# Attention of the fourth layer on one core: row maxima of two heads in one reduction, their three-part split on three engines, 18 heads ahead, and one transfer a side for nine pairs of parts

## What was changed

`AHEAD` goes from 16 to 18 heads. One reduction covers two banks, hence two heads; four banks hold scores of the first pass and two (before, three) those of the second. The split of the maxima goes over ScalarE (first part), VectorE (remainder) and GpSimd (second and third part); each part is sent once it is there. Nine pairs of parts (72 rows, before six pairs and 48 rows) are loaded by one transfer for queries and one for keys, where there were three each, and the parts lie in HBM in an order that allows it. The PV results of all four groups share one bank, and ScalarE copies each group by itself, 256 columns one head later, before 512 columns after every second group. GpSimd's order of work and the order of transfers on SyncE are altered to match.

```diff
 
-    ROWS, FILLED = 96, 48
+
+    ROWS, FILLED, AHEAD = 96, 72, 18
...
     def loaded(self, b, half):
-        return self.heads_in[b % 2][half].at(6 * (b // 2) + 5)
+        return self.heads_in[b % 2][half].at(2 * (b // 2) + 1)
...
     def load(self, b, half):
 
+
         sp, n = self.sync, self.n
-        cols = slice(half * self.HALF, (half + 1) * self.HALF)
-        for x, side, dst in ((0, PAIRS_Q, self.qs[b % 2]), (1, PAIRS_K, self.ks[b % 2])):
-            at = 0
-            for k in (3, 2, 1):
-                first = 8 * side[at]
-                if x == 0:
-                    src = n.parts[0][first:first + 8, b, cols].unsqueeze(0).broadcast_to((k, 8, self.HALF))
-                else:
-                    src = n.parts[1][0:8 * k, b, cols]
-                sp.dma_start(dst[8 * at:8 * (at + k), cols], src).then_inc(*self.heads_in[b % 2][half].up())
-                at += k
+        cols, got = slice(half * self.HALF, (half + 1) * self.HALF), self.heads_in[b % 2][half]
+        q, k = (n.parts[x][0:24, b, cols] for x in range(2))
+        sp.dma_start(self.qs[b % 2][0:72, cols], q.unsqueeze(1).broadcast_to((24, 3, self.HALF))).then_inc(*got.up())
+        sp.dma_start(self.ks[b % 2][0:72, cols], k.unsqueeze(0).broadcast_to((3, 24, self.HALF))).then_inc(*got.up())
 
     def pe_pass1(self, s, bank):
         n, pe, b, h = self.n, self.tensor, s // 16, s % 16
         q, k, ps = self.qs[b % 2], self.ks[b % 2], n.bank(bank)
         if h % 8 == 0:
             pe.wait_ge(*self.loaded(b, h // 8))
-        if s >= 2:
-            pe.wait_ge(*self.mx.at(s - 2))
         for r in range(2):
             ins = pe.matmul(ps[:, r * NS:(r + 1) * NS], q[0:self.ROWS, h * NS + r * 128:h * NS + r * 128 + 128],
                             k[0:self.ROWS, h * NS:(h + 1) * NS], start=True, stop=True)
         ins.then_inc(*self.pass1.up())
 
     def dve_pass1(self, s, bank):
+
         v, b, h = self.vector, s // 16, s % 16
         if b and h % 8 == 0:
             v.wait_ge(*self.mx_t.at(2 * (b - 1) + h // 8))
-        v.wait_ge(*self.pass1.at(s))
-        v.tensor_reduce(self.mxb[:, 2 * h:2 * h + 2], self.n.bank(bank).rearrange("p (r n) -> p r n", r=2), AX, ALU.max,
+        v.wait_ge(*self.pass1.at(s + 1))
+        v.tensor_reduce(self.mxb[:, 2 * h:2 * h + 4], self.n.bank(bank, 1024).rearrange("p (r n) -> p r n", r=4), AX, ALU.max,
                         negate=True).then_inc(*self.mx.up())
 
-    def pe_maxima(self, b, half, bank=5):
+    def pe_maxima(self, b, half, bank):
         pe = self.tensor
-        pe.wait_ge(*self.mx.at(16 * b + 8 * half + 7))
+        pe.wait_ge(*self.mx.at((16 * b + 8 * half + 7) // 2))
+        if b == 0 and half:
+            pe.wait_ge(*self.rest.at(0))
+        elif half:
+            pe.wait_ge(*self.ot.at(2 * (b - 1)))
+        elif b > 1:
+            pe.wait_ge(*self.otT.at(b - 2))
+        pe.transpose(self.n.bank(bank)[0:16, 0:128], self.mxb[:, 16 * half:16 * half + 16], self.c["ident"]).then_inc(*self.mx_t.up())
+
+    def act_maxima(self, b, half, bank):
+        a = self.scalar
         if b:
-            pe.wait_ge(*(self.ot.at(2 * (b - 1)) if half else self.out.at(b - 2) if b > 1 else self.mp.at(1)))
-        elif half:
-            pe.wait_ge(*self.mp.at(0))
-        pe.transpose(self.n.bank(bank)[0:16, 0:128], self.mxb[:, 16 * half:16 * half + 16], self.c["ident"]).then_inc(*self.mx_t.up())
-
-    def dve_maxima(self, b, half, bank=5):
-        v, D, mp, m = self.vector, self.D, self.mparts[half], self.n.bank(bank)[0:16, 0:128]
-        if b:
-            v.wait_ge(*self.max_loaded(b - 1, half))
-        v.wait_ge(*self.mx_t.at(2 * b + half))
-        v.tensor_copy(mp[:, 0, :], m).then_inc(*D.up())
-        v.wait_ge(*D.now())
-        v.tensor_tensor(self.resid, m, mp[:, 0, :], ALU.subtract).then_inc(*D.up())
-        v.wait_ge(*D.now())
-        v.tensor_copy(mp[:, 1, :], self.resid).then_inc(*D.up())
-        v.wait_ge(*D.now())
-        v.tensor_tensor(mp[:, 2, :], self.resid, mp[:, 1, :], ALU.subtract).then_inc(*self.mp.up())
+            a.wait_ge(*self.max_loaded(b - 1, half))
+        a.wait_ge(*self.mx_t.at(2 * b + half))
+        a.activation(self.mparts[half][:, 0, :], self.n.bank(bank)[0:16, 0:128], ACT.Copy).then_inc(*self.hi.up())
+
+    def dve_maxima(self, b, half, bank):
+        v, k = self.vector, 2 * b + half
+        if k:
+            v.wait_ge(*self.low.at(k - 1))
+        v.wait_ge(*self.hi.at(k))
+        v.tensor_tensor(self.resid, self.n.bank(bank)[0:16, 0:128], self.mparts[half][:, 0, :], ALU.subtract).then_inc(*self.rest.up())
+
+    def pool_maxima(self, b, half):
+        g, k, mp = self.gpsimd, 2 * b + half, self.mparts[half]
+        g.wait_ge(*self.rest.at(k))
+        g.tensor_copy(mp[:, 1, :], self.resid).then_inc(*self.mid.up())
+        g.wait_ge(*self.mid.at(k))
+        g.tensor_tensor(mp[:, 2, :], self.resid, mp[:, 1, :], ALU.subtract).then_inc(*self.low.up())
 
     def sp_maxima(self, b, half):
         sp = self.sync
-        sp.wait_ge(*self.mp.at(2 * b + half))
-        for q in range(3):
+        for q, part in enumerate((self.hi, self.mid, self.low)):
             r = self.ROWS + q
+            sp.wait_ge(*part.at(2 * b + half))
             sp.dma_start(self.qs[b % 2][r:r + 1, half * self.HALF:(half + 1) * self.HALF],
                          self.mparts[half][:, q, :]).then_inc(*self.max_in[b % 2][half].up())
 
...
     def put(self, e, u, q):
 
         n, j, x = self.n, u // 2, u % 2
+        to = n.parts[x].rearrange("(d q) b n -> q d b n" if x else "(q d) b n -> q d b n", q=3)[q]
         for bb in range(2):
-            e.dma_start(n.parts[x][8 * q:8 * q + 8, 2 * j + bb, :].rearrange("d (h n) -> h d n", h=16),
+            e.dma_start(to[:, 2 * j + bb, :].rearrange("d (h n) -> h d n", h=16),
                         self.three[u % 3][:, q, bb * NS:(bb + 1) * NS]).then_inc(*n.heads.put[u % 3].up())
 
...
             pe.wait_ge(*s)
         for s in range(128 + 9):
             b, hd = s // 16, s % 16
-            if s < 112:
-                h.pe_pass1(s + 16, s % 2)
+            p = s + h.AHEAD
+            if p < 128:
+                if p % 2 == 0:
+                    pe.wait_ge(*h.mx.at(p // 2 - 2))
+                h.pe_pass1(p, p % 4)
             if s < 128:
-                q, k, ps = h.qs[b % 2], h.ks[b % 2], bank(2 + s % 3)
+                q, k, ps = h.qs[b % 2], h.ks[b % 2], bank(4 + s % 2)
                 if hd % 8 == 0:
                     pe.wait_ge(*h.loaded(b, hd // 8))
                     pe.wait_ge(*h.max_loaded(b, hd // 8))
-                if s >= 3:
-                    pe.wait_ge(*h.exp.at(s - 3))
+                if s >= 2:
+                    pe.wait_ge(*h.exp.at(s - 2))
                 for kt in range(2):
                     ins = pe.matmul(ps[:, kt * NS:(kt + 1) * NS], k[0:h.ROWS + 3, hd * NS + kt * 128:hd * NS + kt * 128 + 128],
                                     q[0:h.ROWS + 3, hd * NS:(hd + 1) * NS], start=True, stop=True)
                 ins.then_inc(*h.pass2.up())
-            m = s - 1
-            if m >= 0 and m % 8 == 7 and m < 112:
-                h.pe_maxima(m // 16 + 1, m % 16 // 8)
+            if s % 8 == 7 and s < 112:
+                h.pe_maxima(b + 1, hd // 8, 7)
             m = s - 2
             if m >= 0 and m % 4 == 3 and m < 128:
                 mb, g4 = m // 16, m % 16 // 4
-                o = bank(6 + g4 // 2)[:, (g4 % 2) * NS:(g4 % 2 + 1) * NS]
+                o = bank(6)[:, (g4 % 2) * NS:(g4 % 2 + 1) * NS]
                 pe.wait_ge(*h.vals.at(mb))
-                if mb and g4 % 2 == 0:
-                    pe.wait_ge(*h.oT.at(2 * (mb - 1) + g4 // 2))
+                if m > 4:
+                    pe.wait_ge(*h.oT.at(m // 4 - 1))
+                if mb and g4 == 1:
+                    pe.wait_ge(*h.out.at(mb - 1))
                 pe.wait_ge(*h.exp.at(m))
                 for g in range(4):
                     u = (4 * g4 + g) % 8
             m = s - 4
             if m >= 0 and m % 8 == 7 and m < 128:
                 mb, half = m // 16, m % 16 // 8
-                pe.wait_ge(*h.oT.at(2 * mb + half))
+                pe.wait_ge(*h.oT.at(4 * mb + 2 * half + 1))
                 if mb < 7:
-                    pe.wait_ge(*h.mp.at(2 * (mb + 1) + half))
+                    pe.wait_ge(*h.rest.at(2 * (mb + 1) + half))
                 else:
-                    pe.wait_ge(*(h.ot.at(14) if half else h.out.at(6)))
+                    pe.wait_ge(*(h.ot.at(14) if half else h.otT.at(6)))
...
             if m >= 0 and m % 16 == 15:
                 pe.wait_ge(*h.ot.at(2 * (m // 16) + 1))
                 for r in range(2):
...
             m = s - 8
             if m >= 0 and m % 16 == 15:
                 pe.wait_ge(*h.otT.at(m // 16))
+                pe.wait_ge(*h.oT.at(min(4 * (m // 16 + 1), 31)))
                 for r in range(2):
```

(83 more changed lines are left out.)

1 line of the change is left out of this document (removed).

## The computation

```python
H, HD = 16, 8
def gated_attention(x, Wqkv, Wout, Wgate):
    b, l, d = x.shape
    qkv = (x @ Wqkv).reshape(b, l, 3, H, HD)
    q, k, v = [jnp.moveaxis(qkv[:, :, i], 1, 2) for i in range(3)]
    attn = jax.nn.softmax(jnp.einsum('bhqd,bhkd->bhqk', q, k) * HD ** (-0.5), axis=-1)
    out = jnp.einsum('bhqk,bhkd->bhqd', attn, v)
    out = jnp.moveaxis(out, 1, 2).reshape(b, l, d)
    return out @ Wout * jax.nn.sigmoid(x @ Wgate)
...
normed = layernorm(x, ln1_g, ln1_b)
attn_out = gated_attention(normed, Wqkv, Wout, Wgate)
blended = ls1 * ((1 - alpha) * ssm_out + alpha * attn_out)
```

## Baseline

| | before |
|---|---|
| time, median of 3 runs | 918.29 us (917.93 to 924.6) |
| profiled execution, its own time | 919.98 us |
| its span | 918.7 us |
| TensorE busy in the span | 680.9 us (74%) |
| VectorE busy | 601.0 us (65%) |
| ScalarE busy | 378.7 us (41%) |
| in 605 to 620 us (inside the attention): TensorE, VectorE, ScalarE, GpSimd busy | 14.48, 13.57, 11.29, 8.08 of 15.00 us |
| row maxima of a head (VectorE, 128x512 from PSUM) x128 | mean 682 ns |
| exponential of a head (ScalarE, 128x512) | mean 597 ns |

### Profiler output for the unedited kernel

One profiled execution on the slowest core, in us unless ns is written; L12 is line 12 of the kernel. 1 busy time (PEld: TensorE's weight loads), 2 busy tenths in 40 slices (PEclk: granted clock), 3 DMA queues, 4 the chain that ended last, 5 costly groups with the idle time before them and its releaser, 6 DMA issues. The chain is left out here.

```text
span 918.7 us, 14405 instructions
## 1 busy us (share of the span) xinstructions
PE 680.9 (74%) x4255; PEld 509.0 (55%) x4255; DVE 601.0 (65%) x1677; ACT 378.7 (41%) x925; POOL 286.0 (31%) x300
## 2 busy tenths in 40 slices
PE   4889957752678749525994978899895389979980
PEld 2889834742566638425883746566563345546650
DVE  5566658537779812187658556799884478865944
ACT  2100224542563323221452343677675045546752
POOL 2353125350000075400100000345531077774651
PEclk9989979775799969857997589899998589999996
DMA  9993001211100051217203541122210033225214
GB/s 283 226 253 127 1 9 50 54 50 46 46 1 1 1 46 20 63 45 314 116 1 75 132 124 38 47 81 78 66 41 2 5 82 83 79 64 150 80 56 140
DMA packets 79563, 72.91 MB, mean 79 GB/s; under 512 B 9618, under 2 KB 73885, under 8 KB 78977
## 3 DMA queue, kind: packets, MB, share of 16 engines
q1 hardware_dynamic: 58880, 53.41, 21.2%
q0 software_dynamic: 7072, 12.38, 5.4%
q10 hardware_dynamic: 13536, 6.21, 3.0%
HBM read 42.83 MB, written 27.42 MB: 76 GB/s over the span
## 5 line engine op out<-in xcount | busy, mean ns | idle before, releaser
L1056 POOL DMA_INDIRECT ys<-work,back_to x101 | 101.8, 1008 | 72.5 <-issue 24.1
L2643 DVE TENSOR_REDUCE work<-banks 128x2 f32<-128x512 f32 x128 | 83.1, 682 | 13.2 <-PE banks L2634 12.1
L982 PE MATMUL banks<-weights,work 128*128 x156 | 84.5, 625 | 0.0
L2634 PE MATMUL banks<-work 96*128 96x256 bf16 x256 | 49.5, 278 | 9.3 <-DVE work L2643 4.8
L776 POOL DMA_INDIRECT xs<-t,idx x48 | 49.4, 1029 | 14.8 <-issue 12.5
L1336 POOL DMA_INDIRECT g<-rows,back_to x16 | 15.3, 958 | 122.9 <-DVE back_to L2054 118.3
L965 PEld LDWEIGHTS banks<-consts,work 128*128 128x128 f32 x156 | 18.0, 141 | 63.2 <-DVE work L3344 36.9
L975 PE MATMUL banks<-weights,work 128*128 x312 | 50.7, 285 | 0.2 <-ACT work L1016 0.2
L3047 PE MATMUL banks<-work 99*128 99x256 bf16 x256 | 48.8, 277 | 1.3 <-issue 1.3
L839 PE MATMUL banks<-consts,g 128*128 128x128 f32 x32 | 7.4, 427 | 47.9 <-DVE g L402 47.9
L975 PEld LDWEIGHTS banks<-weights,work 128*128 128x128 f32 x312 | 40.8, 190 | 2.5 <-issue 1.3
(11 more groups left out here) (492 smaller groups left out, 1903.7 us busy)
## 6 DMA issues: line engine op xcount, KB each, us to landing
weights<-in_w SPq DMA_DIRECT2D x1, 6668.0 KB, 19.6
xs<-zero SPq DMA_DIRECT2D x2, 2580.0 KB, 31.9
work<-xs ACTq DMA_DIRECT2D x78, 64.5 KB
weights<-in_w SPq DMA_DIRECT2D x1, 4569.5 KB, 33.4
weights<-in_r SPq DMA_DIRECT2D x1, 2950.5 KB, 26.3
weights<-in_w SPq DMA_DIRECT2D x1, 2124.5 KB, 12.1
ys<-zero SPq DMA_DIRECT2D x1, 2048.0 KB, 27.0
g<-ys SPq DMA_DIRECT2D x8, 256.0 KB, 3.9
```

What stands on the lines that cost most here:

```text
L982: pe.matmul(bank(mb + n % 4, F), self.hT[n % 4], self.w1[:, bass.ds(off[n] * (F // 128), F)], start=True, stop=True).then_inc(*self.prod1. ...
L1056: g.indirect_dma_start(self.ys[:, :], bass.IndirectOffsetOnAxis(ap=self.n.back_to[:, k:k + 1], axis=0), self.answer(n), None, bounds_check ...
L2634: ins = pe.matmul(ps[:, r * NS:(r + 1) * NS], q[0:self.ROWS, h * NS + r * 128:h * NS + r * 128 + 128], k[0:self.ROWS, h * NS:(h + 1) * NS] ...
L2643: v.tensor_reduce(self.mxb[:, 2 * h:2 * h + 2], self.n.bank(bank).rearrange("p (r n) -> p r n", r=2), AX, ALU.max, negate=True).then_inc(* ...
```

## Expected

It took a TensorE-ScalarE loop, lengthened by the PV copy between two exponentials, to bound the attention. 26 rounds add 4.5 us, the last five 2.5, late loads and clock dips 1.5: +8.5, so 927 us, range 913 to 936.

## Timing with the edit

New time over old: 1.0416, so slower.

| | before | after |
|---|---|---|
| time, median of 10 runs | 919.83 us | 960.56 us (951.34 to 967.94) |
| ratio to before, 95% interval | | 1.0416 [1.0373, 1.0458] |
| span of the profiled execution | 918.7 us | 961.4 us |
| last gate product of the third layer (start) | 494.3 | 503.0 |
| first PV block of the attention (start) | 582.9 | 597.2 |

The change makes the kernel 4.2% slower. Executions fall into a faster and a slower state, and every ratio here compares runs in the faster one alone, so it can differ a little from the quotient of two medians. The 42.7 us between the two profiled executions lie in three places: 8.7 before the fourth layer (494.3 to 503.0), in work that the change leaves alone; 5.6 between there and the first PV block (88.6 to 94.2 us); and 29.6 in the attention (115.2 to 144.8 us). The rest takes 1.2 us less.

A forecast was written before the change was run, and what follows sets the result against it.

The forecast's parts named there:

- The step that failed: Attention loads: two transfers a side instead of six start loads sooner; late loads and clock dips cost 1.5 us.
- The term of 1.5 us: Attention: late loads and dips of the granted clock together add 1.5 us.
- The same sentence: Attention loads: two transfers a side instead of six also start the loads sooner; no size given.
- The step on VectorE: Attention: VectorE set the pace; over 2 us per batch of 16 heads goes, and it stops being the bound.
- The loop between TensorE and ScalarE: Attention rounds: copy between two exponentials makes plain rounds 3.6 us, three in four 4.05 to 4.2, mean about 4.0.
- the 104 of the forecast: Attention: 26 rounds at 4.0 us take 104 us against 99.45 before, so 4.5 more.
- the expected gain: Attention, VectorE: three of four small operations and one start in every two reductions go, over 2 us per 16 heads.

The follow-up runs named there:

- the one of 942 us: The changed kernel with the first pass 16 heads ahead of the second instead of 18; 942.32 us, ratio 1.0215.
- the one of 922 us: The kernel before with the new loads of nine pairs, but the key side in three transfers of 24 rows; 921.8 us, ratio 0.9885.

## Looking back

### Why the prediction was wrong

The prediction was 927 us, 0.9% above before, in a range of 913 to 936; the ratio measured is 1.0416 [1.0373, 1.0458], at 960.56 us. The direction was right, the size was not.

**The main cause: one key transfer of 72 rows, in which 24 rows are repeated three times with the repetition as the slowest index.** With only this transfer cut into three plain ones of 24 rows, and all else of the change in place, the ratio fell from 1.0416 to 1.0124 and the time from 960.56 to 933.18 us. That is 2.9 of the 4.2 points. The query transfer of the same load, also 288 KB into 72 rows but with each row taken three times in a row, was through 3.9 to 4.5 us after the trigger, and the key transfer after 7.4 to 9.6; so it is the pattern and not the size. Put alone on the kernel before, with nine pairs, the single transfer gave a ratio of 1.0172, and cut into three 0.9885, so it costs 2.9 points there too.

**The step that failed** said that the new transfers, fewer in number (one a side in place of three; the prediction wrote two in place of six, which is the count of both sides), start the loads sooner, and put late loads and dips of the clock at 1.5 us together. It counted issues on the queue and not the landing. The issues did get shorter, to 1.6 us for a load where six took 3.0. But the load landed 7.4 to 9.6 us after its trigger, 8.4 in the mean where it was 7.3 before, with the DMA engines busy for a share of only 0.27 to 0.29 in its second part; with three key transfers the same bytes were through in 5 us at 0.65 to 0.71. The term of 1.5 us measured about 20: the first 26 rounds of four heads took 126.48 us in the change and 106.21 us with the key side in three transfers. The Trainium skill, page "DMA: Bandwidth & Descriptors", section "Why a DMA increments its semaphore by 16 and not by 1", says that a transfer uses the largest number of engines up to 16 that divides the size of the slowest dimension on both sides. By that rule the repeated key transfer (72 rows from an outer index of 3) gets 3 engines, and the query transfer or one of 24 rows gets 12. The trace agrees: a load raises its semaphore twelve times by 4.5 us after the trigger and three times at the end, and with three key transfers 48 times, four times twelve. The share agrees in kind: 0.27 of 16 engines is 4 to 5 busy ones, the other traffic included.

**The same sentence left out the lead.** Going from 16 to 18 heads ahead shortens the time between the trigger of a load and its first use from 9 heads to 7. At the 4.0 us a round that the prediction itself forecast, seven heads are 7.0 us, less than the 7.3 us that a load took even before. Where the loads bind, one takes 8.3 to 9.6 us, 1.2 to 1.4 us pass between its landing and the trigger of the next, and eight heads take 9.5 to 10.8 us by that sum; the trace shows 9.6 to 10.8, where they took 7.65 before. With the change at 16 heads ahead, and its key transfer as it is, the ratio was 1.0215 in place of 1.0416. In the changed kernel lead and pattern are not two costs to add: either one put right takes most of the wait away. That does not carry over to faster heads: on the kernel before, with its lead of 9 heads, the slow transfer still cost 2.9 points.

**The step on VectorE held.** The prediction said that it stops being the bound. Its reductions (1221 ns for two heads) waited 52.5 us for TensorE, and it was busy for 587.8 us in place of 601.0. It holds without the slow transfer too: with the key side in three transfers they waited 32.9 us for TensorE, 12.1 before. But VectorE was not all that set the pace before, as the prediction had it: the kernel before with the nine pairs and three key transfers alone, and the reductions left as they were, took 95.37 us for the 26 rounds in place of 99.45.

**The loop between TensorE and ScalarE held where it could be seen.** The prediction said that the PV copy, now between two exponentials, makes a round of four heads 3.6 us when nothing else waits for it and 4.05 to 4.2 when transposes or the projection do, 4.0 in the mean. Once the loads were out of the way, rounds took 3.48, 4.12, 4.12 and 4.51 us, a mean of 4.06; 26 rounds took 106.21 us against the 104 of the forecast, and the last five 17.52 against 17.5. The timeline of that kernel, with the key side in three transfers, has the order of it (start, duration, engine; L3163 exponential, L3173 copy, L3098 transposes, L3068 scores, L3086 PV):

```profile
606.56 0.60 ACT L3163 ACTIVATE tT<-banks 128x512 f32<-128x512 f32 x1 [0.92 <-PE banks L3068]
607.06 0.38 ACT L3173 ACTIVATE xT<-banks 128x256 f32<-128x256 f32 x1
607.32 0.61 ACT L3163 ACTIVATE tT<-banks 128x512 f32<-128x512 f32 x1
607.49 0.66 PE L3098 MATMUL banks<-consts,xT 128*128 128x128 f32 x4 [0.58 <-ACT xT L3173]
608.64 0.38 PE L3068 MATMUL banks<-work 99*128 99x256 bf16 x2
608.95 0.88 PE L3086 MATMUL banks<-tT,work 128*32 128x256 f32 x12
```

ScalarE first waits for scores (0.92 us), copies after one exponential, and TensorE stands 0.58 us before its transposes for that copy; the scores of two heads come behind them, and only then PV. With the copy one head earlier rounds fell to 3.2 to 3.4 us and the kernel from 933.18 to 924.34 us. This is the part of the loss, 9 us, that the prediction had found. In the change as it stands it is probably mostly hidden behind the loads, since the longer of two waits counts; the early copy was not run with the slow transfer, so this is not shown. The forecast of 0.9% above before is near the ratio of 1.0124 of the kernel without the slow transfer.

**Where the expected gain went.** With key transfers and copy both put right the ratio is 1.0035 [0.9996, 1.0074], and the first 26 rounds take 99.24 us, as long as the 99.45 before: the work taken off VectorE brings nothing in this kernel. Where no load is late four heads pass in 3.2 to 3.4 us, seven of them in under 6 us, while a load takes 5.6 to 7.1 us to land, and the chain again shows waits for loads (4.70 us of transfer after the last issue in one of them). The lead of 7 heads is too short for a faster loop as well. The best of the runs took over the new loads alone, on the kernel before with its lead of 9 heads and its reductions, with the key side in three transfers: a ratio of 0.9885 [0.9837, 0.9933]. GpSimd's part in the maxima was not undone by itself.

**Before the attention.** The 5.6 us between the third layer and the first PV block have one large piece: a store of key parts that took 3.90 us before took 8.37 us after, behind the first loads. In the kernel with three key transfers it took 3.97 us, and the stretch 84.4 us in place of 94.2.

**What stays open.** 8.7 us of the difference of the two profiled executions lie before the fourth layer. There the granted clock from 175 to 190 us was 0.89 before and 0.61 after, in work that the change leaves alone. In the kernels of the experiments the end of the third layer, which stood at 494.3 and 503.0 us, stood at 492.2 to 504.9 us, with no relation to their times (492.2 for the one of 942 us, 504.9 for the one of 922 us), so it looks like a difference from execution to execution, but the cause was not found.

### What to carry to other kernels

A transfer that repeats rows should not have the repetition as its slowest index: plain transfers of the distinct rows, though more in number, land sooner than one that reuses them through a short outer index. With the repetition inside, each row several times in a row, one transfer did as well here. Before merging transfers, read in the trace how long a load takes from trigger to landing and how many steps lie between its trigger and its first use; running further ahead with the same buffers shortens that distance. On an engine that runs in order, a copy moved behind one more operation can lengthen the loop by more than its own duration if later matmuls wait for it: here a copy of 0.38 us cost 0.25 us in a plain round of four heads (3.48 against 3.23) and 0.8 in one whose transposes waited for it (4.12 against 3.32).

### What the runs showed of the hardware that was not expected

The pattern of a transfer, at the same bytes and rows, made the difference between data through in 5 us (share 0.65 to 0.71 of the DMA engines) and landing after 7.4 to 9.6 us (0.27 to 0.29 in the second part). Putting the slow pattern on the transfer issued first, 0.8 us earlier, did not make the load end earlier (8.7 us from the trigger), since the transfer behind it then had parts that came late too (six late increments of the semaphore in place of three). Transfers of 4 KB sent behind a load with the slow pattern had their last parts land right behind its last parts, at 622.10 to 622.79 us after 621.93 to 622.08. And a wait of about 2 us for a load, with TensorE busy for 1.05 and then 0.69 of 2.00 us, was followed by a granted clock of 0.51 and 0.63 in the next two stretches of 2 us; in the kernel with three key transfers, which had no such wait, it was 1.00 from 620 to 626 us.
